# Decoder layer on one core: four edits at the seams between its stages

## The chip, the core and the metric

The kernel runs on one core of a Trainium2 chip. The core has five engines that work beside each other and meet only through semaphores: TensorE (PE in the profile; its weight loads are PEld), VectorE (DVE), ScalarE (ACT), GpSimd (POOL) and SyncE (SP), which here only issues DMAs. The metric is the device time of one execution in microseconds (us).

## The reference, cut to what matters

```
x      : (8, 256, 512)         # 2048 tokens in 16 tiles of 128, two tiles to a batch
x1     = x + attention(layernorm(x))           # 16 heads, 90 of 256 keys kept
q, k, v = layernorm(x1), ctx, ctx              # as 32 heads of 8 channels
x2     = x1 + sum_i conv(k_i * v_j, ssm_kernel_h) * q_i      # per head h, over 512 positions
xn     = layernorm(x2)
probs  = softmax(xn @ Wr + br); top 3 of 12 experts a token; ew = softmax(top 3)
out    = sum_e mask_e * w_e * (relu(xn @ w1[e] + b1[e]) @ w2[e] + b2[e])
phi    = sigmoid(relu(mean_tokens(out) @ Wp1 + bp1) @ Wp2 + bp2)     # one number a batch
result = x2 + out * (1 - 0.8 * (phi > 0.7))
```

## The kernel before, in words

The program is a chain of blocks. In a block each engine has a queue of its own, written by hand, and all of them meet at the block's end before the next block begins.

**attention** (L97) goes over the batches, with the queries, keys and values of the next batch prepared during the scores of this one. The last batch has nothing to prepare. It ends with `evac_n` (L567, L569) on DVE, which puts the normalised, transposed `x1` into `qe`.

**convolution** (L853) goes over 32 heads. For head h, SP fetches `cc` (the context, two buffers) and `toe` (the taps, laid out as a Toeplitz matrix, two buffers; `load_toe` for head h waits for the product of head h-2). POOL multiplies the context with itself into `kv` (L1001, L1005; four buffers). PE multiplies `toe` with `kv` (`convolve`, L1147, 20 records a head), ACT takes the result out (`ye`), and DVE multiplies with q and sums (`contract`, L1237, L1241, L1246). After head 3 POOL also issues a DMA that fills `acc`, 4352 KB in DRAM, with zeros. From head 18 on, and for long after the last head, token tiles go through a tail of their own, one after the other: `sum_t` (PE, L1162), `add_conv` (DVE, statistics too), `inverse_std` (POOL), `normalise` (ACT, L1067), `x_t` (PE, L1171), `evac_x` (ACT). Four tiles at a time then get their router logits: `logits_t` (L1183) walks over the four k blocks and inside that over the four tiles, and the four tiles write to four different groups of 32 output rows; `evac_lt` and `logits` turn the result around, and `take_logits` (DVE, L1266) stores it.

**route** (L1297) works on DVE: softmax and the rank of each expert within a token (L1435 to L1452: 22 comparisons and a reduce over 16 x 12 x 12 numbers), counts, slots, and three one-hot products on PE (L1416) whose sum is turned into the table of gather indices `gidx` (L1525). On ACT the two exponentials (L1369) share a queue with four long conversions of the first expert's weights (`upper`, L1373, which wait for their DMA); the second stands behind `upper(0)`. `lower` (L1431, 128 x 2560) makes the second half of a weight's split on DVE; `lower(0)` stands ahead of the index table, `lower(1)` behind it. POOL then issues the gathers of the first two tiles (L1393). DVE goes on with the scatter indices, the weights of the tiles (`wt`) and the first bias.

**experts** (L1546) goes over 59 tiles of 128 gathered tokens. PE runs, for tile i, `h_t(i)`, `first_product(i+1)`, `x_t(i+2)`, `second_product(i)`; POOL runs `h_lo` (L1699), a gather (L1689), `x_lo`, the bias (L1709) and a scatter that adds the tile to `acc` (L1721). DVE splits the weights of the next expert. `lower(2)` and `lower(3)` are here, L1653. At the end SP waits for the last scatter and loads `acc` into `o` (L1637, eight DMAs of 512 KB).

**finish** adds the two tiles of each batch (L1980), sums over tokens on PE (`ps_pool`, L1945), and computes `phi` in a chain of small steps (ACT `pooled`, PE `ps_pt`, `ps_hid`, `ps_z`, DVE `z`), for four batches and then for the other four. Then DVE combines `o` and `x2` (L1995), and SP stores each batch (L1915).

Of the kernel before, what the change touches and what calls it, by code (L numbers as in the profile page):

```python
# [1 line left out]

# [3 lines left out]
F32 = mybir.dt.float32  # L6
# [33 lines left out]
NKV = 4  # L40
QE = 2 * CH
# [12 lines left out]
NSTAGE = 4  # L54
NPART = 4
# [12 lines left out]
HALVES = 2  # L68
BH = B // HALVES
C_GRP = C_TRASH + 1  # L70
NCONST = C_GRP + 2 * BH - 1

# [24 lines left out]
def attention(nc, xs, cst, x, wqT, wkT, wvT, woT, bq, bk, bv, bo, consts, qe, taps, diag, kpad):  # L97

    with ExitStack() as ctx:
# [13 lines left out]
        bias_q, bias_k, bias_v, bias_o = (sb(n, [P, D]) for n in ("bias_q", "bias_k", "bias_v", "bias_o"))  # L113
# [3 lines left out]
        xn = sb("xn", [P, TPB, D])  # L117
        xh, xl = (sb(n, [P, TPB, KD, P], F32R) for n in ("xT_hi", "xT_lo"))
        xkh, xkl = (sb(n, [P, KD, NK], F32R) for n in ("xkT_hi", "xkT_lo"))
        qkb = sb("qkb", [P, 3, D])  # L120
        rc = sb("rc", [P, D])
        rs = sb("rs", [P, D])
# [53 lines left out]
        dve_step = sem("dve_step")  # L176
# [75 lines left out]
        def _(sp):  # L252
# [23 lines left out]
            sp.wait_ge(pad_out, 16)  # L276

# [105 lines left out]
        def _(pool):  # L383
# [54 lines left out]
            inverse_std(B - 2)  # L438
            inverse_std(B - 1)

        @block.vector
        def _(dve):
# [239 lines left out]
            evac_n(B - 1)  # L682

# [169 lines left out]
def convolution(nc, xs, cst, qe, res, ctx_rev, kpad, prob, wr, br, b1, b1_sb, x2d, xnd, acc):  # L853
# [9 lines left out]
    with ExitStack() as ctx:  # L863
# [5 lines left out]

        NCOL = B * NPAIR  # L870
        toe = sb("toe", [P, 2, D])
        cc = sb("cc", [P, 2, LB * B * CE])
        kv = sb("kv", [P, NKV, LB * NCOL])
# [17 lines left out]
        toe_in = [sem("toe_in0"), sem("toe_in1")]  # L891
        cc_in = [sem("cc_in0"), sem("cc_in1")]
        kv_ready = sem("kv_ready")
# [18 lines left out]
        logit_read = sem("logit_read")  # L912
        xn_out = [sem("xn_out0"), sem("xn_out1")]
# [6 lines left out]
        IN_SUMS, IN_TURNED = 7, 5  # L920

# [24 lines left out]
        def _(sp):  # L946
            def load_toe(h):
                if h > 1:
                    sp.wait_ge(conv_done, h - 1)
                sp.dma_start(toe[:, h % 2], bass.AP(tensor=kpad.tensor, offset=h * KPAD, ap=[[1, P], [1, D]]))\  # L950
                    .then_inc(toe_in[h % 2], 16)

            def load_cc(h):
                if h > 1:
                    sp.wait_ge(kv_ready, h - 1)
                row = h * (P * LB * B * CE)
                sp.dma_start(cc[:, h % 2], bass.AP(tensor=ctx_rev.tensor, offset=row,
                                                   ap=[[LB * B * CE, P], [1, LB * B * CE]])).then_inc(cc_in[h % 2], 16)
# [8 lines left out]
            load_cc(0)  # L967
            load_cc(1)
            load_toe(0)
            load_toe(1)  # L970
            load_cc(2)
# [20 lines left out]
        def _(pool):  # L992
            def multiply(h):
# [3 lines left out]
                if h >= NKV:  # L997
                    pool.wait_ge(conv_done, h - NKV + 1)
                buf = h % NKV
                c = cc[:, h % 2]  # L1000
                nc.gpsimd.tensor_tensor(  # L1001
                    view(kv[:, buf], NEAR, [[NPAIR, LB * B], [1, FAR]]),
                    view(c, 0, [[CE, LB * B], [1, FAR]]),
                    view(c, FAR, [[CE, LB * B], [1, FAR]]), ALU.mult)
                nc.gpsimd.tensor_tensor(  # L1005
                    view(kv[:, buf], 0, [[NPAIR, LB * B], [ND - 1, CH], [1, ND - 1]]),
                    view(c, 0, [[CE, LB * B], [1, CH], [0, ND - 1]]),
                    view(c, 0, [[CE, LB * B], [1, CH], [1, ND - 1]]), ALU.mult).then_inc(kv_ready, 1)
# [12 lines left out]

# [17 lines left out]
        def _(act):  # L1039
# [30 lines left out]
            def evac_x(n):  # L1070
                act.wait_ge(xt_done, n + 1)
                if n >= B:
                    act.wait_ge(lt_done, n // GROUP - 1)
# [1047 lines left out]
```

## Time and profile before

| | us |
|---|---|
| median of three runs | 1499.51 (1496.47 to 1501.6) |
| the profiled execution | 1498.73 |
| its span, first to last instruction | 1497.0 |
| PE busy | 1355.4 (91%) |
| DVE busy | 822.0 |
| POOL busy | 841.7 |
| ACT busy | 699.8 |

The profile is of one execution. Its own time is 1.7 us more than its span, since the span begins with the first instruction. A row of the timeline gives start and duration in us, engine, line, operation, output and inputs, shape, a count where rows were merged, and in brackets the idle time of the engine just before and what ended it. PEclk is the granted TensorE clock as a share of 2.4 GHz: 0.50 is 1.2 GHz.

### The profile page before, as it was taken

The numbers are of one execution on the slowest core, as the hardware profiler recorded it, in microseconds if no ns is written. First come the engines' busy times: TensorE is split into PE (matmuls) and PEld (weight loads), VectorE is DVE, ScalarE is ACT, GpSimd is POOL, SyncE is SP. The second block draws the span as 40 slices with busy tenths as digits, with TensorE's granted clock in tenths as the row PEclk, the third lists the DMA queues.
The fourth block names the chain that finished last, engine by engine and source line by source line (L and its number), as shares of the span: only waits on it lengthen the run. The fifth ranks groups of instructions, "written<-read, shape, count | busy, mean of one in ns | idle before, by whom it ended". The sixth has DMA issues, their size and how long they took to land. (4 is left out here: it accounts for less than half of the span.)

```text
span 1497.0 us, 27687 instructions
## 1 busy us (share of the span) xinstructions
PE 1355.4 (91%) x7832; PEld 1115.5 (75%) x7833; DVE 822.0 (55%) x1167; ACT 699.8 (47%) x1883; POOL 841.7 (56%) x955
## 2 busy tenths in 40 slices
PE   5899998699995259999999999999999999999974
PEld 3777776477774148888888888888888888888861
DVE  6788886489997776547074435547444462000004
ACT  3667666245554324544444454544444444544430
POOL 0466443344564047676677667676767676665630
PEclk9999999899997569999999999999999999999996
DMA  7000000253333426446264435446444443241216
GB/s 267 1 1 0 0 0 2 73 190 99 115 115 140 158 73 160 107 114 164 42 171 105 123 86 131 111 114 167 102 116 97 120 120 69 68 129 28 35 15 231
DMA packets 75463, 148.23 MB, mean 99 GB/s; under 512 B 9056, under 2 KB 13664, under 8 KB 74912
## 3 DMA queue, kind: packets, MB, share of 16 engines
q1 hardware_dynamic: 60384, 110.89, 23.7%
q0 software_dynamic: 14320, 35.40, 11.9%
q10 hardware_dynamic: 720, 1.45, 0.3%
q8 instruction: 21, 0.34, 0.1%
q14 instruction: 18, 0.15, 0.0%
HBM read 115.11 MB, written 32.59 MB: 99 GB/s over the span
## 5 line engine op out<-in xcount | busy, mean ns | idle before, releaser
L1830 PE MATMUL ps_h<-w_hi,xh 128*128 x708 | 247.2, 361 | 1.5 <-ACT xh L1756 1.4
L1831 PE MATMUL ps_h<-w_lo,xh 128*128 x708 | 242.4, 355 | 0.0
L1853 PE MATMUL ps_y<-w_hi,hh 128*128 x590 | 237.1, 402 | 4.4 <-issue 4.4
L1648 DVE TENSOR_TENSOR w_lo<-stage,w_hi 128x512 f32 x220 | 218.3, 992 | 27.0
L1854 PE MATMUL ps_y<-w_lo,hh 128*128 x590 | 232.1, 393 | 0.0
L1709 POOL TENSOR_TENSOR y<-y,b_sb 128x512 f32<-128x512 f32 x58 | 80.2, 1382 | 210.4 <-ACT y L1781 210.4
L1699 POOL TENSOR_TENSOR hl<-h,hh 128x1280 fp32r<-128x1280 f32 x59 | 182.1, 3086 | 16.8 <-ACT hh L1775 16.2
L1762 ACT ACTIVATE h<-ps_h 128x512 f32<-128x512 f32 x177 | 80.6, 527 | 199.4 <-POOL hl L1699 190.6
L1147 PE MATMUL ps_b<-kv,toe 128*128 128x288 f32 x640 | 162.2, 415 | 12.2 <-DMA toe<-kpad 8.7
L1781 ACT ACTIVATE y<-ps_y,wt 128x512 f32<-128x512 f32 x59 | 40.6, 688 | 272.3 <-PE ps_y L1857 272.3
L1835 PE MATMUL ps_h<-w_hi,xl 128*128 x708 | 164.9, 355 | 0.0
L1771 ACT ACTIVATE h<-ps_td,b_now 128x128 f32<-128x128 f32 x590 | 159.0, 392 | 3.8 <-PE ps_td L1843 1.2
L1147 PEld LDWEIGHTS ps_b<-kv,toe 128*128 128x128 f32 x640 | 123.1, 194 | 47.5 <-DMA toe<-kpad 9.6
L1830 PEld LDWEIGHTS ps_h<-w_hi,xh 128*128 128x128 f32 x708 | 133.7, 189 | 22.3 <-issue 2.1
L1831 PEld LDWEIGHTS ps_h<-w_lo,xh 128*128 128x128 f32 x708 | 133.7, 189 | 20.3
L1857 PE MATMUL ps_y<-w_hi,hl 128*128 x590 | 144.9, 392 | 0.0
L1646 DVE CAST w_hi<-stage 128x512 f32 x220 | 137.9, 627 | 5.0 <-DMA stage<-in_wcat 4.5
L1657 DVE TENSOR_TENSOR turn<-wt 128x1 f32<-128x1 f32 x11 | 3.8, 342 | 244.1 <-PE ps_h L1835 244.1
L1835 PEld LDWEIGHTS ps_h<-w_hi,xl 128*128 128x128 f32 x708 | 120.4, 189 | 19.2
L1853 PEld LDWEIGHTS ps_y<-w_hi,hh 128*128 128x128 f32 x590 | 111.5, 189 | 26.8 <-issue 4.6
L1857 PEld LDWEIGHTS ps_y<-w_hi,hl 128*128 128x128 f32 x590 | 110.8, 188 | 24.4
L1854 PEld LDWEIGHTS ps_y<-w_lo,hh 128*128 128x128 f32 x590 | 111.5, 189 | 22.6
(246 smaller groups left out, 2430.1 us busy)
## 6 DMA issues: line engine op xcount, KB each, us to landing
stage<-in_wcat SPq DMA_DIRECT2D x220, 256.0 KB, 3.0
toe<-kpad SPq DMA_DIRECT2D x32, 256.0 KB, 3.4
cc<-in_ctx_rev SPq DMA_DIRECT2D x32, 192.0 KB, 3.5
w_lo<-in_wcat SPq DMA_DIRECT2D x4, 1280.0 KB, 11.8
acc<-added_c POOLq DMA_DIRECT2D x1, 4352.0 KB, 16.7
x2d<-xs SPq DMA_DIRECT2D x16, 256.0 KB, 2.3
xnd<-xn_c SPq DMA_DIRECT2D x16, 256.0 KB, 2.0
w_hi<-x2d SPq DMA_DIRECT2D x2, 2048.0 KB, 12.5
```

Of the source, the lines that this page charges most:

```text
L1147: last = nc.tensor.matmul(view(ps[:], (4 * par + l) * 512, [[SPAN, B], [1, NPAIR]]), toe[:, par, (l - m) * P:(l - m + 1) * P], kv[:, buf, ...
L1646: nc.vector.tensor_copy(hi, stage[:, c % NSTAGE]).then_inc(w_rounded, 1)
L1648: nc.vector.tensor_tensor(lo, stage[:, c % NSTAGE], hi.bitcast(F32), ALU.subtract).then_inc(split_done, 1)
L1699: nc.gpsimd.tensor_tensor(hl[:], h[:], hh[:].bitcast(F32), ALU.subtract).then_inc(hl_ready, 1)
L1762: nc.scalar.activation(h[:, lo:hi], ps_h[:, c, 0:hi - lo], ACT.Copy).then_inc(h_evac, 1)
L1771: last = nc.scalar.activation(h[:, k * P:(k + 1) * P], ps_t[:, k // 4, (k % 4) * P:(k % 4 + 1) * P], ACT.Relu, bias=b1_now[:, k:k + 1])
L1830: nc.tensor.matmul(out, x_hi, part(w_hi, e, k * FF + lo, hi - lo), start=(k == 0), stop=False)
L1831: nc.tensor.matmul(out, x_hi, part(w_lo, e, k * FF + lo, hi - lo), start=False, stop=False)
L1835: last = nc.tensor.matmul(out, xl[:, k * P:(k + 1) * P], part(w_hi, e, k * FF + lo, hi - lo), start=False, stop=(k == KD - 1))
L1853: nc.tensor.matmul(ps_y[:], h_hi, part(w_hi, e, KD * FF + k * D, D), start=(k == 0), stop=False)
L1854: nc.tensor.matmul(ps_y[:], h_hi, part(w_lo, e, KD * FF + k * D, D), start=False, stop=False)
L1857: last = nc.tensor.matmul(ps_y[:], hl[:, k * P:(k + 1) * P], part(w_hi, e, KD * FF + k * D, D), start=False, stop=(k == KF - 1))
```

## The change

Four edits, at four seams.

1. **Attention to convolution.** `cc`, `toe` and `kv` of heads 0 and 1 live in memory that the last batch of attention no longer uses. SP fetches them inside the attention block, after the last query, key and value are turned; POOL makes the two products there, ahead of its last `inverse_std`. `toe` has four buffers instead of two, and `cc` of a head is asked for ahead of its `toe`.
2. **Ranks in the tail.** `logits_t` now works on one tile at a time, with its four k blocks behind each other, and the last four tiles' products stand between the last `x_t`. The softmax and the ranks move from `route` into the convolution: `order(0)` for 12 tiles behind `take_logits(2)`, `order(1)` for 4 behind `take_logits(3)`. In `route` the remaining exponential stands ahead of all four `upper`.
3. **Tables in the experts' stage.** `route` ends with the one-hot products. The index table, the first gathers, `lower(0)`, `lower(1)`, scatter indices, `wt` and the first bias are the first work of `experts`, in this order, with a semaphore `tabs_ready`.
4. **Gate inside the last product.** `finish` is gone. Once the scatter of tile 56 has landed, SP loads `acc` early in four DMAs of 1 MB, into weight memory that is free by then; the scatter of tile 57 waits for them. DVE adds the pairs, PE sums six batches over tokens ahead of `second_product(58)` and two behind it, and sums the last two tiles straight from `y`, with a matrix that says which token belongs to which batch. The chain to `phi` runs once for eight batches. After the last scatter, `o` is loaded as before; each batch is combined as it lands, and SP stores it.

```diff
--- attention: SP, then POOL
+            sp.wait_ge(qkt_done, 3 * B)
+            sp.wait_ge(roped, 3 * B)
+            sp.wait_ge(p_evac, p_qkv(B - 1, 2) + 1)
+            for h in range(AHEAD):
+                fetch_cc(sp, cc, cc_in, ctx_rev, h)
+            for h in range(AHEAD):
+                fetch_toe(sp, toe, toe_in, kpad, h)
...
             inverse_std(B - 2)
+            pool.wait_ge(xt_done, 2 * B)
+            for h in range(AHEAD):
+                pool.wait_ge(cc_in[h], 16)
+                pair_products(nc, cc, kv, h).then_inc(kv_ready, 1)
             inverse_std(B - 1)
--- convolution: SP
             def load_toe(h):
-                if h > 1:
-                    sp.wait_ge(conv_done, h - 1)
+                if h >= NTOE:
+                    sp.wait_ge(conv_done, h - NTOE + 1)
+                fetch_toe(sp, toe, toe_in, kpad, h)
...
-            for h in range(2, SH):
+            for h in range(NTOE, SH):
+                load_cc(h)
                 load_toe(h)
-                if h + 1 < SH:
-                    load_cc(h + 1)
--- convolution: ACT, PE, DVE
             for n in range(12, NT):
+                if n == NT - 2:
+                    exp(0)
...
-                    for m in range(GROUP):
-                        last = nc.tensor.matmul(lt[m * HD:(m + 1) * HD, 0:P], wr_sb[:, k],
-                                                xT[:, (g % 2) * GROUP + m, k * P:(k + 1) * P],
-                                                start=(k == 0), stop=(k == KD - 1))
+                    last = nc.tensor.matmul(lt[m * HD:(m + 1) * HD, 0:P], wr_sb[:, k],
+                                            xT[:, n % B, k * P:(k + 1) * P], start=(k == 0), stop=(k == KD - 1))
                 last.then_inc(lt_done, 1)
+
+            def four_logits_t(g):
+                for n in range(GROUP * g, GROUP * (g + 1)):
+                    logits_t(n)
...
             for n in range(13, NT):
                 x_t(n)
-            logits_t(3)
+                logits_t(n - 1)
+            logits_t(NT - 1)
             logits(3)
...
             take_logits(2)
+            order(0)
             take_logits(3)
-            dve.wait_ge(logit_read, NT // GROUP)
+            order(1)
--- route: ACT
-            exp(0)
-            upper(0)
-            exp(1)
-            for q in range(1, NPART):
+            act.wait_ge(exp_in, 3)
+            nc.scalar.activation(ex[:], ex[:], ACT.Exp).then_inc(exp_out, 1)
+            for q in range(NPART):
                 upper(q)
--- experts: DVE at its beginning
+            v.tensor_copy(gidx[:], tok_).then_inc(tabs_ready, 1)
+            dve.wait_ge(gi_ready, 2)
+            lower(0)
+            lower(1)
+            note(v.tensor_scalar(to_, tok_, trash, None, ALU.subtract))
...
+            v.tensor_reduce(wt[:], tile_w, AX_X, ALU.add).then_inc(tabs_ready, 1)
+            dve.wait_ge(b2_in, 16)
+            v.tensor_scalar(b2_sb[:, 0], b2_sb[:, 0], wexp[:, 0:1], None, ALU.mult).then_inc(b2_ready, 1)
+            dve.wait_ge(xl_ready, 2)
--- experts: SP at its end
+            sp.wait_ge(split_done, E * NCHUNK)
+            sp.wait_ge(h_done, 3 * NTILE + 1)
+            sp.wait_ge(added, 16 * (NTILE - LATE))
+            for i in range(B // 2):
...
+                             sums[:, rows * i:rows * (i + 1)]).then_inc(early_in[i], 16)
             sp.wait_ge(added, 16 * NTILE)
...
+            for b in range(B):
+                sp.wait_ge(gated, TPB * (b + 1))
+                sp.dma_start(dst[:, TPB * b:TPB * (b + 1)], o[:, TPB * b:TPB * (b + 1)]).then_inc(stored, 16)
--- experts: DVE, POOL, PE at the end
+            for b in range(B):
+                dve.wait_ge(early_in[b // 2], 16)
+                pair = early(b)
+                nc.vector.tensor_tensor(pair[:, 0], pair[:, 0], pair[:, 1], ALU.add).then_inc(paired, 1)
...
+            for b in range(B):
+                dve.wait_ge(o_in[b], 16)
+                for t in range(TPB * b, TPB * (b + 1)):
+                    nc.vector.scalar_tensor_tensor(o[:, t], o[:, t], z[:, b:b + 1], x2[:, t], ALU.mult, ALU.add)\
+                        .then_inc(gated, 1)
...
+                if isinstance(i, int) and i == NTILE - LATE:
+                    for done in early_in:
+                        pool.wait_ge(done, 16)
...
+            def pool_early(b):
+                pe.wait_ge(paired, b + 3)
+                for k in range(KD):
+                    last = nc.tensor.matmul(ps_pool[:, k * B + b:k * B + b + 1], early(b)[:, 0, k * P:(k + 1) * P],
+                                            ones, start=True, stop=True)
+                return last
...
                 if w1_next:
                     first_product(i + 1, expert_of(i + 1), False)
+                else:
+                    pe.wait_ge(paired, 2)
+                    for b in range(POOL_FIRST):
+                        pool_early(b)
...
+            for b in range(POOL_FIRST, B):
+                last = pool_early(b)
+            last.then_inc(gate_pe, 1)
+            pe.wait_ge(small_in, 16 * len(end_small))
+            for n in range(LATE):
+                pool_late(n)
+            gate_of()
```

## Rows read from the trace of the kernel before

**Rows 1.** Windows: busy us by engine, PEclk, DMA share, GB/s.
```profile
470.00:472.00 2.00, 2.00 (x31) 1.57 (x34) 1.29 (x2) 1.12 (x2) 0.00 (x0) 0.50 0.44 166
...
560.00:1440.00 880.00, 880.00 (x4605) 747.77 (x4604) 355.12 (x463) 412.50 (x1029) 595.23 (x680) 1.00 0.43 106
```
**Rows 2.** Timeline from attention to the first heads, and `cc`'s landing.
```profile
274.77 0.69 DVE L569 COPY qe<-bank 128x512 f32<-128x512 f32 x1 [2.26 <-PE bank L699]
275.75 0.35 SPq L957 DMA_DIRECT2D cc<-in_ctx_rev  x1
281.13 22.15 PE L1147 MATMUL ps_b<-kv,toe 128*128 128x288 f32 x80 [6.40 <-DMA toe<-kpad]
...
290.83 1.52 DVE L1237 TENSOR_TENSOR prod<-ye,qx 128x1280 f32<-128x1280 f32 x1 [15.38 <-ACT ye L1057]
314.52 1.52 DVE L1237 TENSOR_TENSOR prod<-ye,qx 128x1280 f32<-128x1280 f32 x1 [4.38 <-ACT ye L1057]
DMA to landing us min/median/max: 2.4/3.5/8.7
```
**Rows 3.** Timeline of PE and DVE in the tail and the first part of route.
```profile
447.99 5.02 PE L1147 MATMUL ps_b<-kv,toe 128*128 128x288 f32 x20
470.57 1.94 PE L1183 MATMUL ps_b<-xT_c,wr_sb 128*32 128x128 f32 x32
491.86 0.21 DVE L1266 TENSOR_TENSOR prob<-ps_b,br_sb 128x48 f32<-128x48 f32 x1 [6.77 <-PE ps_b L1192]
492.63 0.35 DVE L1435 TENSOR_REDUCE col<-prob 128x16 f32<-128x192 f32 x1 [0.56 <-PEq L863]
494.87 3.82 DVE L1448 TENSOR_TENSOR work<-prob 128x176 f32<-128x176 f32 x22
501.32 0.36 DVE L1453 TENSOR_TENSOR ex<-prob,col 128x192 f32<-128x192 f32 x1
503.55 0.36 DVE L1457 SCALAR_TENSOR_TENSOR ex<-rank,ex 128x192 f32<-128x192 f32 x1 [1.16 <-ACT ex L1369]
```
**Rows 4.** Timeline around the first gathers, and their landing (L1393).
```profile
531.88 0.19 DVE L1525 CAST gidx<-tile_f 128x59 uint32<-128x59 f32 x1
532.74 3.64 POOL L1393 DMA_INDIRECT xg<-xnd,gi  x1 [0.29 <-POOL gi L1390]
541.23 1.09 PE L1815 MATMUL ps_xd<-cst,xg 128*128 128x128 f32 x4 [11.02 <-ACTq L1748]
544.90 5.56 DVE L1653 TENSOR_TENSOR w_lo<-w_lo,w_hi 128x2560 fp32r<-128x2560 f32 x2 [4.67 <-POOL xl L1695]
545.01 2.77 POOL L1683 TENSOR_TENSOR tick<-wt 128x1 f32<-128x1 f32 x1
DMA to landing us min/median/max: 3.6/4.9/6.1
```
**Rows 5.** Timeline of the end; landing of `o`'s loads; one window of DMA.
```profile
1430.20 1.61 POOL L1721 DMA_INDIRECT acc<-y,si  x1 [2.11 <-issue]
1446.16 0.50 PE L1853 MATMUL ps_y<-w_hi,hh 128*128 x1 [4.39 <-issue]
1457.31 1.57 POOL L1721 DMA_INDIRECT acc<-y,si  x1 [8.32 <-issue]
1462.06 3.99 SPq L1637 DMA_DIRECT2D w_lo<-acc  x8
...
DMA to landing us min/median/max: 3.6/7.4/11.0
...
1469.00:1471.00 2.00, 2.00 (x4) 0.35 (x3) 0.81 (x2) 0.00 (x0) 0.00 (x0) 0.60 1.05 386
...
1480.09 14.09 SPq L1915 DMA_DIRECT2D out<-g_sb  x8
1482.47 0.59 ACT L1924 ACTIVATE pooled<-ps_pool 4x512 f32<-4x512 f32 x1 [4.67 <-PE ps_pool L1945]
1488.40 5.39 DVE L1995 SCALAR_TENSOR_TENSOR g_sb<-w_lo,z,w_hi 128x512 f32<-128x512 f32 x8
```

More of the change, by code:

```diff
@@ L94, in do, with attention @@
         self.eng.wait_ge(self.sem, self.base + self.n)
-def attention(nc, xs, cst, x, wqT, wkT, wvT, woT, bq, bk, bv, bo, consts, qe, taps, diag, kpad):
+def attention(nc, xs, cst, x, wqT, wkT, wvT, woT, bq, bk, bv, bo, consts, qe, taps, diag, kpad, ctx_rev, front, ahead, dve_step, moved):
     with ExitStack() as ctx:
@@ L112, in attention @@
         WQ_, WK_, WV_, WO_ = range(4)
-        bias_q, bias_k, bias_v, bias_o = (sb(n, [P, D]) for n in ("bias_q", "bias_k", "bias_v", "bias_o"))
+        xn = front[:, 0:TPB * D].rearrange("p (t d) -> p t d", t=TPB)
+        rc, rs = (front[:, (TPB + i) * D:(TPB + i + 1) * D] for i in range(2))
+        qkb = front[:, (TPB + 2) * D:(TPB + 5) * D].rearrange("p (j d) -> p j d", j=3)
+        bias_q, bias_k, bias_v = (front[:, (TPB + 5 + i) * D:(TPB + 6 + i) * D] for i in range(3))
+        bias_o = sb("bias_o", [P, D])
+        toe, cc, kv, toe_in, cc_in, kv_ready = ahead
         stats = sb("stats", [P, TPB, 6])
@@ L682, in _ @@
             evac_n(B - 1)
+            moved(tail)
         @block.tensor
@@ L868, in sem @@
             return ctx.enter_context(nc.semaphore(name))
+        prob, rank, col = ranked
+        ex = sb("ex_c", [P, NT, E])
+        work = sb("work_c", [P, NT * E * E])
         NCOL = B * NPAIR
-        toe = sb("toe", [P, 2, D])
-        cc = sb("cc", [P, 2, LB * B * CE])
-        kv = sb("kv", [P, NKV, LB * NCOL])
+        toe, cc, kv, toe_in, cc_in, kv_ready = ahead
+        toe = toe + [sb(f"toe{i}", [P, D])[:] for i in range(len(toe), NTOE)]
+        kv = kv + [sb(f"kv{i}", [P, LB * NCOL])[:] for i in range(len(kv), NKV)]
         ye = sb("ye", [P, 2, LB * B * YE])
@@ L1025, in _ @@
             pool.wait_ge(zeroed, 1)
-            for h in range(SH):
+            for h in range(AHEAD, SH):
                 multiply(h)
@@ L1283, in _ @@
             take_logits(2)
+            order(0)
             take_logits(3)
[L1285 removed]
+            order(1)
+            moved(steps)
 def q_tile(qe, b, t):
@@ L1546, in experts @@
+            moved(steps)
 def experts(nc, cst, w_hi, w_lo, stage, stage_in, split_done, wcat, b2, b2_sb, b2_in, b2_ready, b1_sb, xnd, x2d, x2,
-            x2_in, acc, first, end, tabs):
+            x2_in, acc, first, end, gate, out, tabs, book, dve_step, moved):
     gidx, sidx, wt, eid, tstart_i, wexp = tabs
     gi, xg, gi_ready, g_in = first
+    tile_f, cnt, ps_t = book
     o, o_in, end_small, small_in = end
@@ L1800, in _ @@
                 tile(i, i % 2, i + 1 < NTILE, i + 2 < NTILE)
+            act.wait_ge(gate_pe, POOLED)
+            nc.scalar.activation(pooled[:], ps_pool, ACT.Copy, scale=1.0 / S).then_inc(gate_act, 1)
+            act.wait_ge(gate_pe, HIDDEN)
+            for c in range(KP):
+                last = nc.scalar.activation(hid[:, c], ps_hid[:, c * B:(c + 1) * B], ACT.Relu, bias=bp1_sb[:, c:c + 1])
+            last.then_inc(gate_act, 1)
+            act.wait_ge(gate_dve, 2)
+            nc.scalar.activation(z[:], z[:], ACT.Exp, scale=-1.0).then_inc(gate_act, 1)
         @block.tensor
@@ L2007, in decoder_layer @@
+            for b in range(POOL_FIRST, B):
+                last = pool_early(b)
+            last.then_inc(gate_pe, 1)
+            pe.wait_ge(small_in, 16 * len(end_small))
+            for n in range(LATE):
+                pool_late(n)
+            gate_of()
 def decoder_layer(nc, out, **a):
```

488 lines of the change are left out of this document (230 added, 258 removed).

## Prediction

> **What bounds the kernel now.** I read the windows by stage first, then the timeline of each engine at every seam. From 560 to 1440 us PE is busy in all 880 us at full clock [rows 1]. No edit touches this stretch, so it is carried along unchanged: what the front gains or loses arrives at the end in full. In the convolution DVE bounds: its three instructions on a head follow each other with no idle time, but for two waits, 15.38 us before the first head and 4.38 us before the fifth [rows 2]. In the tail no engine is full, and a tile goes from PE to DVE, POOL, ACT and back to PE, so that each step's delay is the next one's. In route DVE runs alone, so its busy time is the stage's time. At the end, after the last scatter (1457.31), come one after the other: its landing (SP goes on at 1462.06), the load of `acc`, two gate chains, and the stores [rows 5].
>
> **Edit 1, heads 0 and 1 fetched in the last batch.** DVE's last copy of attention ends at 275.46 and the new block's first work is at 275.75; PE starts its first product only at 281.13, on `toe` [rows 2]. With `toe`, `cc` and `kv` there, PE can start at about 275.8. Gain 5.3. What is late next is DVE's first `contract`, which follows PE by 9.7 us (290.83 less 281.13): PE still comes out of a sparse stretch, so I let head 0 take as long as before. SP's new DMAs stand behind nothing that SP has to do in that block; POOL's two products stand ahead of its last `inverse_std`, in a wait of 18 us that POOL has there, and cost nothing. Without that cover they would cost their own 5 us at most.
>
> The 4.38 us ahead of head 4 come when the zero fill of `acc` shares the DMA engines with `toe` and `cc`; their worst landing is 8.7 us against a median of 3.5 [rows 2]. `toe` is now asked for four heads ahead instead of two, some 19 us, and `cc` goes ahead of it. DVE's step is 4.85 us a head, so a `cc` asked for behind POOL's product of head h-2 has two steps less that product's own 2.35, 7.3 us, until POOL wants it, and some 2.7 us more until DVE would notice. 10 is over 8.7, so I take the stall as gone: 4.4. Bounds: all of it, or 1 us left by each of two late fetches, 2.4. Edit 1: 9.7 (7.5 to 10.5).
>
> **Edit 2, ranks in the tail.** DVE idles 6.77 us ahead of the last `take_logits` (485.09 to 491.86), then needs 8.69 us in route from the first maximum (492.63) to the finished ranks (501.32) [rows 3]. Split in two, the element work is the same and the fixed cost is paid twice. A 48-element instruction takes 0.21 us and a 192-element one 0.35 [rows 3], 1 ns an element; the 22 comparisons over 2112 elements take 3.82, of which 1.8 are then fixed. So 12 tiles cost 8.69 - 1.4 = 7.3 us (a quarter of the elements less: 0.55 in the comparisons, 0.6 in the reduce, 0.25 in the five others), and 4 tiles 4.5. In place of 8.69 behind the last logits there are 0.5 of overhang and 4.5: a gain of 3.7 if the tail itself is no slower.
>
> It is slower, I think. Before, a group of logits is 16 products, 32 records, in 1.94 us at half clock [rows 1, 3]: 61 ns a record. A convolution record of 288 columns takes 0.25 us at full clock [rows 3], so 128 columns alone would be 112 ns at full and 223 at half clock. The old order thus ran nearly four records side by side, one for each group of 32 output rows. The new order puts the four k blocks of one tile behind each other, into the same rows; only the last record of a tile can run beside the first of the next. Four tiles are then 13 steps of 0.22 us, 2.9 us at full clock and 5.8 at half, in place of about 1.0 and 1.94. The Trainium skill's "TensorE: Matmul & The Clock Gate", Part 3: Packing small matmuls, speaks against this edit: small products run concurrently when their outputs start in different groups of 32 partitions, measured there at 2.38 times for three, and 3.07 for four that differ in their input rows; by the latter, as an estimate, a group takes 1.94 x 3.07 = 6.0 us at half clock, and edit 2 comes out 0.2 us worse at most than by the rows.
>
> Group 0 hides in PE's idle time. Group 1 starts at 470.57, ahead of `sum_t(10)`, for which DVE waits. In the trace PE is at half clock in 470 to 472 [rows 1] and back at full from about 474 on; with 3.4 us at half and 1.1 at full clock the group ends 2.5 later than it did, and the following transposes then run at full clock: `add_conv(10)` is 1.95 late. Group 2 starts as soon as it may, and delays `sum_t(15)` by another 0.45. `order(0)` and with it the ranks slip by 2.4. The last group gains nothing: DVE is still in `order(0)` when its logits arrive. Net 3.7 - 2.4 = 1.3. Bounds for the slip: 0 (side by side as before) and 7.5 (half clock throughout both groups).
>
> In route DVE waits 1.16 us for the second exponential behind `upper(0)` [rows 3]; now it stands ahead and is done when DVE needs it: 1.1. The first weights' loads and conversions, 20 us long, start 7 us later with route and are needed some 30 us after that: nothing. Edit 2: 2.4 (range -2.7, a loss, to 4.8).
>
> **Edit 3, tables in the experts' stage.** From the table's end (531.88 + 0.19 = 532.07) to the first transposition (541.23) are 9.16 us [rows 4]: lower(1), scatter indices, `wt`, the bias, then the block's end. The first gather lands 6.1 us after its issue at 532.74 [rows 4], at 538.8. Without the block's end PE would wait for the gather alone. When does it land now? POOL's first issue took 3.64 us; the other lands 3.6 after its issue. DVE's 128 x 2560 instruction blocks POOL: POOL's `tick`, one element, started at 545.01 under `lower(2)` and took 2.77, until that one ended, while `lower(3)` followed with no gap (5.56 for two) [rows 4]. So POOL gets through in the seam between two. Now `lower(0)` and `lower(1)` stand behind the table: `lower(0)` from +0.47 to +3.25, the issue done by +4.15, landing 2.5 later at +6.65, PE at +6.7. Gain 9.16 - 6.7 = 2.5. The table itself comes at the same place: `lower(0)` no longer stands ahead of it, but a block's end (0.56 [rows 3]) does. The tables that are moved run under PE's first product, 14 us long; POOL's `x_lo(0)` may wait 0.9 for one of their instructions, and is not needed for 3.5. Bounds: POOL not let in until +6.03, landing +9.4, a loss of 0.3; or not blocked at all, first gather landed 3.6 after its issue at +0.67, PE at +4.3, gain 4.9. On the latter the Trainium skill has a rule, in "SBUF — State Buffer", Who interferes with whom: a two-input DVE instruction takes only the read side of the port pair it shares with GpSimd, while descriptors need the write side. By it the issue would not wait; the trace does not agree, 3.64 us against 1 unhindered, and I go by the row.
>
> **Edit 4, gate inside the last product.** Early loads start when scatter 56 has landed. Scatter 58 was issued at 1457.31 and SP went on 4.75 later; so 1430.20 + 4.75 = 1434.95 [rows 5]. 4 MB need as long as the loads of `o` did: first 512 KB after 3.6, then about 1.35 each. The third MB, batches 4 and 5, is there at about 1445.7; two additions and eight small products later, 1447.8 or so, `second_product(58)` can start, against 1446.16 [rows 5]. It is late by 1.9 (bounds: 0, and 4 if the third MB comes 2 later). The scatter of tile 57 goes from 1443.6 to about 1449 and `h_lo(58)` behind it in POOL's queue ends near 1453; PE wants it for its last third, then at 1454: hidden by 1 us. What the scatter is late by costs nothing, as the last scatter comes 8 later.
>
> The gate: from the last pooled sum (1482.47) to the factors (1488.40) are 6 us [rows 5]; with the late rows and eight batches I take 8.5 after the last product's end, some 1465, before the first part of `o` can be there (1462.06 + 1.9 + 3.6 = 1467.6). Hidden, by 2.
>
> So the end is loads and stores. In the load the DMA engines are full at 386 GB/s [rows 5]. The eight stores are asked for while the loads still run: 8.39 MB at 390 GB/s are 21.5 us. From SP's 1462.06 + 1.9: 2.3 until data flows, 21.5, 1.5 of stragglers (the last load lands 11.0 after its issue at 1465.6, 1.5 after the rate would have it), 0.4 to the end: 1489.6 against 1497.0. Edit 4: 7.4. Bounds: 5 if the product is 4 late; 12 if stores flow beside the loads at no cost (combine of the last batch 1.35, then 2.8 until the store is there).
>
> **Sum.** 9.7 + 2.4 + 2.5 + 7.4 = 22.0. The profiled execution is 1498.73, 0.8 under the median of 1499.51: 1476.7 and 1477.5. I predict 1477.
>
> **Rivals.** (a) *The tail eats the ranks*: half clock throughout, edit 2 loses 2.7; 1482. For it: PE's clock is at 0.50 around group 1; against: it rises soon after. (b) *The early reads hold the last tile*: 5 us more; 1482. For it: PE waits for 3 of 4 MB. (c) *Stores run beside the loads*: 1472. Against: the share of 1.05. (d) *The zero fill stalls a head anyway*, since it now comes 5 us earlier, closer to `cc` 5 and 6: 1481. (e) *The gather is not let in*, +6.03 for want of a seam: 1480. (h) *The gather is never blocked*, issued at +0.67 and landed 3.6 later: 1475. For it nothing in rows 4, where both long instructions of DVE held POOL. That is what the rule of the Trainium skill's "SBUF — State Buffer" above would do. (f) *The other side, slower than before*: `second_product(58)` now depends on DRAM. It decides if the third early MB lands later than about 1468, 22 us after my estimate; with reads that took 11.0 at worst in eight I see no reason. (g) *Edit 1 does not do what it says*, if another engine holds head 0 (1482).
>
> **Chances.** Forecast 0.48 (its own range 1473 to 1481), a 0.12, b 0.10, c 0.10, d 0.08, e 0.04, h 0.03, g 0.02, f and no change 0.03. The measurement tells 0.3%, 4.5 us, from no change; all but f lie beyond it. Faster 0.95, same 0.03, slower 0.02. Two rivals together reach 1487, all of the good bounds 1466; range 1468 to 1486.
>
> **What the changed profile would show.** PE's first convolution product at most 0.5 us behind the block's first work; no DVE idle over 1 us from head 1 to 17; `logits_t` as 8 records a tile in about 0.9 us at full clock; route's DVE beginning with the subtraction, no wait at L1457; first transposition 6.7 us behind the table; PE's `pool_early` broken by waits for DMA; DMA share near 1 from the first load of `o` to the end. Wrong it would be if `logits_t` kept its 61 ns a record at half clock, if the third early MB is after 1447 on the old clock, or if stores end within 4 us of the last combine.

## The result, and the profile after

| | us |
|---|---|
| kernel before, 20 runs | 1498.45 (1495.42 to 1501.68) |
| changed kernel, 20 runs | 1493.27 (1489.19 to 1496.94) |
| ratio | 0.9959 (0.995 to 0.9967) |
| profiled execution, span | 1495.83, 1494.1 |

The change makes the kernel 0.4% faster, some 5 us of the 22 that were forecast; 1493 lies outside the range. To see where the rest went, both traces are cut at the same events. First the rows of the kernel before that stand nowhere yet: DVE's last reduce of the convolution, and PE's second product (`ps_y`) of tile 0, of a tile in the middle with the transpositions (`ps_td`) behind it, and of tile 56, and the transpositions of tile 58.

```profile
462.27 2.29 DVE L1246 TENSOR_REDUCE res<-prod 128x256 f32<-128x2048 f32 x1
562.60 0.48 PE L1853 MATMUL ps_y<-w_hi,hh 128*128 x1
700.24 0.48 PE L1853 MATMUL ps_y<-w_hi,hh 128*128 x1
707.21 1.25 PE L1843 MATMUL ps_td<-cst,h 128*128 128x128 f32 x10
1418.71 0.48 PE L1853 MATMUL ps_y<-w_hi,hh 128*128 x1
1440.51 1.25 PE L1843 MATMUL ps_td<-cst,h 128*128 128x128 f32 x10
```

The changed kernel from the end of attention to the gathers, beside [rows 2 to 4]: PE's first head, DVE's first and fifth `contract`, the last reduce, the second group of router products, the third `take_logits`, the first instruction on the finished ranks, then the table, `lower(0)` and `lower(1)`, the first gather and the first transposition.

```profile
277.77 0.69 DVE L584 COPY qe<-bank 128x512 f32<-128x512 f32 x1 [2.62 <-PE bank L715]
278.94 11.37 PE L1185 MATMUL ps_b<-front 128*128 128x288 f32 x37 [1.21 <-PEq L103]
288.28 1.52 DVE L1280 TENSOR_TENSOR prod<-ye,qx 128x1280 f32<-128x1280 f32 x1 [9.81 <-ACT ye L1087]
307.72 2.04 DVE L1280 TENSOR_TENSOR prod<-ye,qx 128x1280 f32<-128x1280 f32 x1
455.69 2.29 DVE L1289 TENSOR_REDUCE res<-prod 128x256 f32<-128x2048 f32 x1
463.99 4.14 PE L1222 MATMUL ps_b<-xT_c,wr_sb 128*32 128x128 f32 x32
482.05 0.17 DVE L1333 TENSOR_TENSOR prob<-ps_b,br_sb 128x48 f32<-128x48 f32 x1
494.71 0.36 DVE L1473 TENSOR_TENSOR ex<-prob,col 128x192 f32<-128x192 f32 x1 [0.56 <-PEq L905]
495.69 0.35 DVE L1477 SCALAR_TENSOR_TENSOR ex<-rank,ex 128x192 f32<-128x192 f32 x1
523.53 0.19 DVE L1705 CAST gidx<-stage 128x59 uint32<-128x59 f32 x1
524.21 5.56 DVE L1691 TENSOR_TENSOR w_lo<-w_lo,w_hi 128x2560 fp32r<-128x2560 f32 x2 [0.49 <-POOL gi L1849]
524.39 3.66 POOL L1852 DMA_INDIRECT xg<-xnd,gi  x1 [0.29 <-POOL gi L1849]
530.50 1.11 PE L1947 MATMUL ps_xd<-cst,xg 128*128 128x128 f32 x4 [8.17 <-DMA xg<-xnd,gi]
```

The changed kernel in the experts' stage, at the same places, and the window of [rows 1].

```profile
550.96 0.48 PE L1985 MATMUL ps_y<-w_hi,hh 128*128 x1
706.42 0.48 PE L1985 MATMUL ps_y<-w_hi,hh 128*128 x1
713.51 1.25 PE L1975 MATMUL ps_td<-cst,h 128*128 128x128 f32 x10
1421.57 0.48 PE L1985 MATMUL ps_y<-w_hi,hh 128*128 x1
...
560.00:1440.00 880.00, 880.00 (x4527) 737.32 (x4527) 338.87 (x458) 408.67 (x1021) 586.05 (x673) 1.00 0.42 105
```

The end of the changed kernel, beside [rows 5]: the transpositions of tile 58, the sums over tokens of batches 4 and 5 (`ps_xd`), the last second product, the last scatter, the loads of `o`, the first combines, and one window of the loads.

```profile
1443.76 1.25 PE L1975 MATMUL ps_td<-cst,h 128*128 128x128 f32 x10
1449.73 3.55 PE L1996 MATMUL ps_xd<-cst,w_hi 128*128 128x1 f32 x16
1453.15 0.77 PE L1985 MATMUL ps_y<-w_hi,hh 128*128 x1
1464.79 1.57 POOL L1835 DMA_INDIRECT acc<-y,si  x1 [7.91 <-DVE y L1758]
1469.72 3.99 SPq L1671 DMA_DIRECT2D w_lo<-acc  x8
1473.97 6.71 DVE L1783 SCALAR_TENSOR_TENSOR w_lo<-w_lo,xf,w_hi 128x512 f32<-128x512 f32 x10
...
1474.00:1476.00 2.00, 0.00 (x0) 0.00 (x0) 2.00 (x4) 0.00 (x0) 0.00 (x0) 0.50 1.05 396
```

Differences between neighbouring events, from these rows and those of before:

| from ... to | before | after | gain | forecast |
|---|---|---|---|---|
| start ... last copy into `qe` | 274.77 | 277.77 | -3.0 | 0 |
| ... last reduce of the convolution | 187.50 | 177.92 | 9.6 | 9.7 |
| ... ranks used (`ex<-prob,col`) | 39.05 | 39.02 | 0.0 | 1.3 |
| ... table (`gidx`) | 30.56 | 28.82 | 1.7 | 1.1 |
| ... first transposition | 9.35 | 6.97 | 2.4 | 2.5 |
| ... second product of tile 0 | 21.37 | 20.46 | 0.9 | 0 |
| ... second product of tile 56 | 856.11 | 870.61 | **-14.5** | 0 |
| ... end of the span | 78.3 | 72.5 | 5.8 | 7.4 |

The seventh line is the one that matters. PE is busy without a gap and at full clock there, before and after, and its instructions are the same; but in 880 us it gets through 4527 records (a record is one entry of PE in the trace) instead of 4605 [rows 1]. The 30 records of one second product take 7.09 us from the first to the transpositions behind them (706.42 to 713.51) where they took 6.97 (700.24 to 707.21). Each record of 512 columns follows the one before after 233 ns instead of 229.

### The profile page after: what moved, and what is told of

It is laid out like the page before. It is cut to its first block, busy times and chain, and to the rows that moved or that the text cites. A ratio compares the mean times of both kernels' runs of the same rounds, so it can differ in the third digit from the quotient of the medians.

```text
span 1494.1 us, 27777 instructions
## 1 busy us (share of the span) xinstructions
PE 1379.5 (92%) x7868; PEld 1135.9 (76%) x7869; DVE 819.8 (55%) x1197; ACT 698.1 (47%) x1878; POOL 842.6 (56%) x955
## 4 chain that ended last, share of the span: by engine, by line
PE 62%; DMA 2%; DVE 0%; SPq 0%; issue 0%; ACT 0%; DVEq 0%; POOL 0%; POOLq 0%
PE ps_h L1962 9%; PE ps_h L1967 9%; PE ps_h L1963 9%; PE ps_y L1985 9%; PE ps_y L1986 9%; PE ps_y L1989 9%; PE ps_td L1975 4%; PE ps_xd L1947 2%; DMA w_lo<-acc 1%; PE ps_xd L1996 0%; DMA xg<-xnd,gi 0%; DMA acc<-y,si 0%; DVE w_lo L1783 0%; SPq L1671 0%; DVE w_lo L1752 0%
## 5 line engine op out<-in xcount | busy, mean ns | idle before, releaser
L1962 PE MATMUL ps_h<-w_hi,xh 128*128 x708 | 251.5, 367 | 1.5 <-ACT xh L1878 1.4
L1687 DVE TENSOR_TENSOR w_lo<-stage,w_hi 128x512 f32 x220 | 226.6, 1030 | 28.6 <-DVE w_hi L1685 2.9
L1986 PEld LDWEIGHTS ps_y<-w_lo,hh 128*128 128x128 f32 x590 | 111.3, 189 | 24.8
L1685 DVE CAST w_hi<-stage 128x512 f32 x220 | 126.5, 575 | 5.2 <-DMA stage<-in_wcat 4.3
L1835 POOL DMA_INDIRECT acc<-y,si x59 | 101.1, 1714 | 29.4 <-issue 14.9
## 6 DMA issues: line engine op xcount, KB each, us to landing
acc<-added_c POOLq DMA_DIRECT2D x1, 4352.0 KB, 17.4
```

Source lines behind the costliest of these rows:

```text
L1685: nc.vector.tensor_copy(hi, stage[:, c % NSTAGE]).then_inc(w_rounded, 1)
L1687: nc.vector.tensor_tensor(lo, stage[:, c % NSTAGE], hi.bitcast(F32), ALU.subtract).then_inc(split_done, 1)
L1835: pool.indirect_dma_start(acc, bass.IndirectOffsetOnAxis(ap=si[:, par:par + 1], axis=0), y[:, par], None, compute_op=ALU.add).then_inc(add ...
L1962: nc.tensor.matmul(out, x_hi, part(w_hi, e, k * FF + lo, hi - lo), start=(k == 0), stop=False)
L1986: nc.tensor.matmul(ps_y[:], h_hi, part(w_lo, e, KD * FF + k * D, D), start=False, stop=False)
```

## The experiments

What differs for PE in that stage is where its operands lie. For each product PE loads one operand (`xh`, `xl`, `hh` or `hl`) and streams the other past it (`w_hi` or `w_lo`). The changed kernel keeps `rank` (16 x 12 numbers, 768 bytes a partition) and `col` (2 x 16, 128 bytes) from the tail to route, and allocates them ahead of `xs`. All that is later allocated at the place of `xs`, the operands `xh`, `xl`, `hh`, `hl` of the experts' stage among them, moves by 896 bytes. The weights `w_hi` and `w_lo` are allocated from the other end of the memory and stay:

```diff
-            prob = sb(mid, "prob", [P, NT, E])
+            ranked = (sb(mid, "prob", [P, NT, E]), sb(mid, "rank", [P, NT, E]), sb(mid, "col", [P, 2, NT]))
```

**1. Move them on to 1024 bytes.**

```diff
+            sb(mid, "pad", [P, 32])
```

> The changed kernel with 128 unused bytes a partition behind col, so that xh, h, hh and hl of the experts' stage lie 1024 bytes behind their place in the kernel before instead of 896; nothing else is edited. From the first second product of tile 0 to that of tile 56 the kernel before needs 856.1 us (562.60 to 1418.71) and the changed one 870.6 (550.96 to 1421.57), PE being busy without a gap in both: a 512-column product follows the last one after 229 ns on average there and after 233 here. Theory 'place': the step hangs on where the stationary operands lie; with the old alignment the stretch is back at 856 to 858 us and the time at 1479 to 1481. Rival 'phase or company': the step is set by something else (how PE comes into the stage, or what the other engines and the DMAs do beside it); the stretch stays at 870 to 871 and the time at 1493.

Measured: 1477.91 us, ratio to before 0.9858 (0.9843 to 0.9873). The stretch is back:

```profile
549.82 0.48 PE L1985 MATMUL ps_y<-w_hi,hh 128*128 x1
1405.88 0.48 PE L1985 MATMUL ps_y<-w_hi,hh 128*128 x1
```

856.06 us. 128 unused bytes give back all that the stretch had lost, and the time is within 1 us of the 1477 forecast for the change.

**2. Move those of the kernel before.**

```diff
             prob = sb(mid, "prob", [P, NT, E])
+            sb(mid, "pad", [P, 224])
```

> The kernel before with 896 unused bytes a partition behind prob, which is where the changed kernel keeps rank and col; nothing else is edited, and the operands of the expert products lie where they lie in the changed kernel. Theory 'place': the stretch from tile 0 to tile 56 grows from 856 to 870 us and the time from 1498.5 to 1512 or 1513. Rival 'phase or company': 856 us and 1498.5, as nothing but addresses differs.

Measured: 1515.35 us, ratio 1.0101 (1.0085 to 1.0116).

```profile
565.06 0.48 PE L1853 MATMUL ps_y<-w_hi,hh 128*128 x1
1435.66 0.48 PE L1853 MATMUL ps_y<-w_hi,hh 128*128 x1
```

870.60 us. Theory "place" holds in both directions; no instruction of the four edits takes part in the loss, since this kernel has none of them. The interval is 12.7 to 17.4 us and holds the 14.5.

**3. The pair products out of attention.** The first line of the table was the second thing to explain.

```diff
--- attention, POOL
-            pool.wait_ge(xt_done, 2 * B)
-            for h in range(AHEAD):
-                pool.wait_ge(cc_in[h], 16)
-                pair_products(nc, cc, kv, h).then_inc(kv_ready, 1)
--- convolution, POOL, first in its queue
+            for h in range(AHEAD):
+                multiply(h)
```

> The changed kernel with POOL's pair products of heads 0 and 1 moved out of the attention block to the beginning of POOL's queue in the convolution; the early fetches stay. Theory 'POOL in DVE's way': the products hold DVE's normalise (2.71 us for two instead of 1.00) and by that the end of attention, whose last copy into qe starts at 277.8 instead of 274.8; without them it is back at 274.8 to 275.1, PE's first convolution product comes 3 us behind the block's first work, and the time is the same or up to 1 us shorter. Rival 'clock': the 3.0 us come from PE, whose products at 254 and 266 us ran at half clock in the changed kernel's profile and at full clock before; normalise is back at 1.00, the end of attention need not be (whichever clock is granted), and the products in the convolution cost 2.5 to 3 us: 1496.

Measured: 1495.75 us, ratio 0.9978 (0.9969 to 0.9986), 2.5 us above the changed kernel, as the rival had it (1496) and not the theory.

```profile
249.99 0.99 DVE L575 TENSOR_SCALAR xn<-xs,mv,rstd 128x512 f32<-128x512 f32 x2
273.59 0.69 DVE L580 COPY qe<-bank 128x512 f32<-128x512 f32 x1 [2.62 <-PE bank L711]
277.05 12.90 PE L1183 MATMUL ps_b<-front 128*128 128x288 f32 x40 [3.49 <-POOL front L885]
```

The products do hold DVE's normalise (2.71 us with them, 0.99 without). But from there to the last copy into `qe` it is 21.2 us in the sixth experiment and 24.8 in the ninth, with the same attention code, products included, 23.6 here without them and 21.8 before. The end of attention lies between 271.85 and 278.91 us in the 14 profiles of this study, in no order that follows the edits. The clock granted to PE goes with it in part: from 0 to 90 us it is 0.96 here and in the fourth experiment, whose normalise comes 3 to 4 us earlier than in the changed kernel, and 0.92 in the ninth, the latest of those with this attention; but at 0.94 the last copy starts anywhere from 271.85 (the sixth) to 277.77 us (the changed kernel), with 274.77 before. The 11 profiles with the products in attention average 275.5, the three without them 275.8. So the -3.0 is scatter, as far as these profiles can tell, and no effect of the change is shown.

What the early products are worth is less certain. PE waits 3.5 us behind the end of attention without them and 1.2 with them, 2.3 less; by the first instruction on the ranks 1.2 of that are left (218.13 us after the last copy into `qe` here, 216.94 in the changed kernel). The medians differ by 2.5.

**4. The router's products packed as before.**

```diff
-                for n in range(GROUP * g, GROUP * (g + 1)):
-                    logits_t(n)
...
+                for k in range(KD):
+                    for m in range(GROUP):
+                        last = nc.tensor.matmul(lt[m * HD:(m + 1) * HD, 0:P], wr_sb[:, k],
+                                                xT[:, (GROUP * g + m) % B, k * P:(k + 1) * P],
+                                                start=(k == 0), stop=(k == KD - 1))
+                last.then_inc(lt_done, GROUP)
```

> The changed kernel with the old order of the router's small products for groups 0 to 2 (k outside, the four tiles inside); the last four tiles stay one by one. Theory 'side by side': in the old order four records run beside each other; groups 0, 1, 2 take 1.1, 1.9 and 1.1 us instead of 3.43, 4.14 and 3.22, the last take_logits comes 2 to 4 us earlier against the last contraction of the convolution (31.5 us behind it in the changed kernel, 27.3 before), and the time is 2 to 4 us shorter, 1489 to 1491. Rival 'hidden': the groups stand in idle time of PE, or order(0) on DVE ends last whatever PE does; less than 1 us.

Measured: 1489.89 us, ratio 0.9942 (0.9926 to 0.9957), 3.4 us under the changed kernel.

```profile
450.74 2.29 DVE L1299 TENSOR_REDUCE res<-prod 128x256 f32<-128x2048 f32 x1
459.03 1.94 PE L1235 MATMUL ps_b<-xT_c,wr_sb 128*32 128x128 f32 x32
473.35 0.17 DVE L1343 TENSOR_TENSOR prob<-ps_b,br_sb 128x48 f32<-128x48 f32 x1
486.02 0.36 DVE L1483 TENSOR_TENSOR ex<-prob,col 128x192 f32<-128x192 f32 x1 [0.56 <-PEq L905]
```

Group 1 takes 1.94 us again, as in [rows 3], instead of 4.14. The third `take_logits` stands 22.6 us behind the last reduce, as before (484.91 less 462.27), instead of 26.4, and the ranks come 3.7 earlier (35.28 instead of 39.02). So the old order does run the products side by side, and the new one cost edit 2 all that moving the ranks could have won.

**5. A place of its own for each operand.** From here the question was what about the place counts.

```diff
+        sb("gap0", [P, 8])
         xh = sb("xh", [P, KD * P], F32R)
+        sb("gap1", [P, 8])
         xl = sb("xl", [P, KD * P], F32R)
...
+        sb("gap2", [P, 8])
         hh = sb("hh", [P, FF], F32R)
+        sb("gap3", [P, 40])
         hl = sb("hl", [P, FF], F32R)
```

> The changed kernel with unused bytes between the small tiles of the experts' stage, so that each stationary operand has a place of its own modulo 256: xh 64, xl 96, hh 128, hl 32 (before: all 160; changed kernel: all 32; the weights are at 224 in all). Only the steps from product to product are read. Theory 'bit 7' (each operand's own place, its upper or lower 128 bytes of 256): the ten pairs with hh step by 229 ns as before, all with xh, xl and hl by 233 as in the changed kernel. Rival 'distance' (the place of the stationary operand relative to the weights, 64 bytes before them is good): none is at the old distance, all step by 233 or by a third value. Rival 'line of 64 bytes': xh and hh, at its beginning, step by less than 229, as nothing then straddles a line; by 213 at best, which the same products of 512 columns reach nowhere yet.

Measured: 1494.87 in one run; a second product takes 7.08 us, the first 7.09. None is as fast as before, `hh` in the upper half of 256 bytes neither, so "bit 7" falls; being at the beginning of a 64-byte line doesn't help either. The steps are irregular (228 to 238 ns), perhaps because operands at different places follow each other; that is not shown. The run agrees with "distance", but doesn't show it.

**6. The weights moved after the operands.**

```diff
+                late.enter_context(nc.sbuf_tensor("pad_w", [P, 32], F32, side="right"))
                 w_hi = late.enter_context(nc.sbuf_tensor("w_hi", [P, 2, WS], F32R, side="right"))
```

> The changed kernel with the weights w_hi and w_lo (and stage, b2, xg below them) 128 bytes lower, at 96 modulo 256 instead of 224; xh, xl, hh and hl stay where the changed kernel has them, at 32. Theory 'distance': stationary and moving operand again lie 64 bytes apart as in the kernel before, and the stretch from tile 0 to tile 56 is back at 856 us. Rival 'own place': only the stationary operand's address counts, and the stretch stays at 870.6.

Measured: 1476.12 in one run, and

```profile
546.18 0.48 PE L1985 MATMUL ps_y<-w_hi,hh 128*128 x1
1402.23 0.48 PE L1985 MATMUL ps_y<-w_hi,hh 128*128 x1
```

856.05 us, with `xh` and `hh` where the changed kernel has them. Moving the weights (and `stage`, `b2_sb`, `gi` and `xg`, which lie below them) does what moving the other operand did in experiment 1. So it is the distance between the operand that PE loads and the one that it streams, and not the place of either.

**7. Padding and packing together.** The edits of 1 and 4.

> The changed kernel with the 128 unused bytes of the first experiment and the packed router products of the fourth. If the two gains are independent (15 us in the experts' stage, 3.7 us between the last contraction and the first total): 1474 to 1475. If the ranks in the tail were hidden behind something else once the experts run faster: 1478.

Measured: 1473.13 us, ratio 0.983 (0.9812 to 0.9847). The two gains add up within the interval: 1493.27 less 15.4 and 3.4 is 1474.5.

**8. Four batches ahead of the last product.**

```diff
-POOL_FIRST = 6
+POOL_FIRST = 4
```

> The previous kernel with four instead of six batches summed ahead of second_product(58). In the changed kernel's profile that product starts 9.4 us after the end of second_product(57) (5.6 before), and 3.4 of these are the 16 records of batches 4 and 5 at half clock. Theory 'early reads hold the last tile': without them it starts 3 to 3.5 us earlier, the last scatter and the loads of o too, and the gate, later by the records that moved behind the product (1.8 to 3.4 us), is hidden under the loads: 1471 to 1472. Rival 'gate': the gate already ends only when the first part of o lands, so it comes after it now and the end does not move, or by less than 1 us: 1474.

Measured: 1472.02 us, ratio 0.9817 (0.9801 to 0.9832).

```profile
1422.28 1.25 PE L1985 MATMUL ps_td<-cst,h 128*128 128x128 f32 x10
1427.89 0.79 PE L1995 MATMUL ps_y<-w_hi,hh 128*128 x1 [0.68 <-issue]
1435.24 2.57 PE L1999 MATMUL ps_y<-w_hi,hl 128*128 x10 [1.09 <-POOL hl L1820]
1440.23 1.57 POOL L1845 DMA_INDIRECT acc<-y,si  x1 [4.92 <-DVE y L1768]
```

The product starts 5.6 us behind the transpositions, as before, against 8.6 in experiment 7. A new wait takes part of it back: PE waits 1.09 us for `hl`, which stands in POOL's queue behind the scatter of tile 57, and that for the early reads. The last scatter is 1.9 us nearer (18.0 us behind the transpositions, 19.8 in experiment 7), the time 1.1 lower, which the intervals don't separate. The first combine is 2.4 us later against the scatter, and that costs next to nothing: 29.5 us from the scatter to the end, 29.3 in experiment 7.

**9 and 10. Other distances.** The edit of 5 with other gaps (numbers of 4 bytes): 40 in front of `xh` and 8 in front of `hh`, then 56 and 40.

> The changed kernel with unused bytes that put xh and xl at 192 modulo 256 and hh and hl at 224; the weights stay at 224. Distance, moving operand less stationary operand modulo 256: 32 in the first product, 0 in the second (64 in the kernel before, 192 in the changed one). Only the steps are read. Theory 'one good distance': 64 alone gives 229 ns, and both products step by 233 here. Rival 'a conflict in some distances': 64 is the middle of what is free, and the step falls to 229 or, at a distance still freer, towards 213 ns, what 512 columns take at 2.4 columns a ns.

> The changed kernel with unused bytes that put xh and xl at 0 modulo 256 (distance 224 to the weights) and hh and hl at 160 modulo 256 but 928 modulo 1024 (distance 64 modulo 256 as in the kernel before, 64 modulo 512 and 1024 instead of 320). Theory 'modulo 256': the second product steps by 229 ns, the first by 233, unless 224 is a good distance too. Rival 'a longer period': the second product steps by 233, since its distance differs from that of before modulo 512.

Measured in one run each: 1484.97 and 1485.96. Of experiment 9, then of 10, a second product, its transpositions, a first product (`ps_h`) and what follows it (`ps_xd`):

```profile
705.26 0.48 PE L1987 MATMUL ps_y<-w_hi,hh 128*128 x1
712.19 1.25 PE L1977 MATMUL ps_td<-cst,h 128*128 128x128 f32 x10
713.20 0.48 PE L1964 MATMUL ps_h<-w_hi,xh 128*128 x1
720.28 0.60 PE L1949 MATMUL ps_xd<-cst,xg 128*128 128x128 f32 x4
```

```profile
702.49 0.48 PE L1987 MATMUL ps_y<-w_hi,hh 128*128 x1
709.46 1.25 PE L1977 MATMUL ps_td<-cst,h 128*128 128x128 f32 x10
710.47 0.48 PE L1964 MATMUL ps_h<-w_hi,xh 128*128 x1
717.56 0.60 PE L1949 MATMUL ps_xd<-cst,xg 128*128 128x128 f32 x4
```

Distance 0: 6.93 us for a second product, steps of 227 ns. Distance 32: 7.08 for a first product. In experiment 10 the second product needs 6.97, as at the old place, with a distance that is the same modulo 256 and another modulo 512: of the two periods it is 256. Distance 224: 7.09. Neither reading of experiment 9 holds as it was put: 64 is not the only good distance, and the step at distance 0 falls by 2 ns, not towards 213.

**11 and 12. Distance 0 for both products,** at two places: experiment 8 with 192 unused bytes behind `col` instead of 128; then 160, and the weights 32 bytes lower.

> The kernel of the eighth experiment (packed router products, four batches ahead of the last product) with 192 unused bytes behind col instead of 128: xh, xl, hh and hl at 224 modulo 256, the same place as the weights, distance 0. In the ninth experiment the second product alone was at distance 0: 6.93 us from its first to its last step instead of 6.97, settled steps of 227 ns instead of 229. Theory 'distance 0 is best': both products gain, 0.035 us a tile and product, 2 to 4 us over 58 tiles; the stretch from tile 0 to tile 56 takes 852 to 854 us and the time is 1468 to 1470. Rival 'the other product spoiled it': the 227 came from the mixture in that kernel; the stretch stays at 856 and the time at 1472.

> The same with distance 0 as well, but stationary operands and weights all at 192 modulo 256, a multiple of 64, where they have been at an odd multiple of 32 in every kernel so far but for parts of the fifth, ninth and tenth. Theory 'only the distance counts': as the previous kernel, 852 to 854 us. Rival 'the line counts too': with neither operand straddling a line of 64 bytes the steps fall below 227 ns, at best to 213, which would make the stretch up to 50 us shorter.

Measured: 1473.03 us, ratio 0.9818 (0.98 to 0.9835), and 1470.65, ratio 0.9812 (0.9796 to 0.9827). The stretch of experiment 11 is

```profile
547.47 0.48 PE L1995 MATMUL ps_y<-w_hi,hh 128*128 x1
1402.78 0.48 PE L1995 MATMUL ps_y<-w_hi,hh 128*128 x1
```

855.31 us, and 855.87 in the last one (545.61 to 1401.48), against 856.05. The second product gains 0.06 us a tile in experiment 11 (6.90), the first loses 0.05 (7.00), since its products of 256 columns now step by 120 ns instead of 113. Distance 0 is worth under 1 us here, where 2 to 4 were expected, and the line of 64 bytes nothing. Experiments 7, 8, 11 and 12 beat both kernels, by 1.7 to 1.9% the one before, and their intervals don't tell them apart.

## Why the prediction was wrong

**The step that failed** is the first: "No edit touches this stretch, so it is carried along unchanged". No instruction was edited there, but two tiles kept from one stage to the next moved PE's operands by 896 bytes, and 856.11 us became 870.61. With that put right by 128 bytes, the same four edits give 1477.91 where 1477 was forecast. That it comes so near is in part luck: in that profile the ranks bring nothing of the 1.3 us forecast and attention ends 1.8 later than before, while the table and the first product bring 1.7 that were not forecast. The prediction weighed instructions, queues and waits, and not allocations; no rival was of this kind. The Trainium skill's "TensorE: Matmul & The Clock Gate", section "Step-by-step: what each phase is for", says that loading the next weights doesn't take read bandwidth from the running product, as PE reads through two independent ports. From that alone one would not expect the distance between the two operands to count; in experiments 1, 2 and 6 it takes or gives back 14.5 us, and the measurement decides.

**Edit 1** came out as worked out: 9.6 of 9.7. PE starts 1.17 us behind the last copy into `qe` (6.36 before), DVE's first `contract` follows 9.3 later, and of the 4.38 us ahead of head 4 nothing is left but an instruction that takes 0.5 longer. The pair products were costed at nothing for POOL's wait alone. They hold DVE's normalise by 1.7 us; a cost at the end isn't shown.

**Edit 2**: the direction was right and a term was mis-sized, the slip of `order(0)`, 2.4 forecast and 3.7 measured (26.36 less 22.64, from the last reduce to the third `take_logits`). Group 1 ran at nearly the forecast 4.5 us (4.14), but by two misses that cancel: PE was at half clock for almost all of it (0.56 granted from 464 to 468.1, where 1.1 us at full clock had been forecast), and the 32 records took less than the 5.8 worked out for half clock. It left 1.7 of the slip. Group 2 was put at 0.45 and left the other 2, as PE was partly at half clock again (0.72 from 474 to 480, against 1.00 from 480 to 484 before). Together they ate the 3.7 of the ranks whole. Group 0, hidden as forecast, took 3.43 us instead of 1.11, 3.1 times, but at 0.69 of the clock from 449 to 453 where the kernel before had 0.94 (455 to 457.1); group 1, near half clock in both, took 2.1 times as long (4.14 and 1.94). The Trainium skill's "TensorE: Matmul & The Clock Gate", Part 3: Packing small matmuls, has 3.07 for four, from which the prediction estimated 6.0 us for a group; the trace at like clocks stays below both. The exponential gave 1.2, with 1.1 forecast.

**Edit 3**: 2.4 of 2.5. POOL's issue took 3.66 us again under two long DVE instructions and came through behind the first. The rule of the Trainium skill's "SBUF — State Buffer", Who interferes with whom, by which, as the prediction used it, the issue would not have waited, doesn't agree with this row either. A further 0.5 in the table's own chain and 0.9 in the first product, six records at half clock instead of twelve, were not forecast.

**Edit 4**: 5.8 of 7.4, and 7.3 in experiment 1 (1476.81 less 1405.88 is 70.93). `second_product(58)` is late by 3.74 (9.39 us behind the transpositions instead of 5.65), not by 1.9: batches 4 and 5 are 16 records of 0.21 us at half clock, where I had put two additions and all their products at 2.1. The gate isn't hidden by 2 in this profile: the first combine starts at 1473.97, 0.7 after the first 512 KB of `o` can have landed (1469.72 and 3.5, the shortest landing). In experiments 1 and 7 it is, as DVE waits 1.55 and 2.03 us for `o` there. Loads and stores take 24.3 us from SP's first load to the end instead of the 25.6 forecast, the DMA engines being full (1.05). Two misses of opposite sign leave the sum near, which is luck.

Of the rivals, (a) and (b) came true in part: the tail ate the gain of the ranks, 1.3 us more than forecast, and the early reads hold the last product 1.8 us longer than forecast, not 5. (c), (e), (g) and (h) did not happen, and (d) is the 0.5 us above.

## What to carry to other kernels

A stage that no edit touches is carried along unchanged only if its operands stay where they are: read a diff's allocations as well, and count a busy engine's records per microsecond before and after, as a step that grew by 2% shows in no wait. Where PE bounds with 4-byte operands, note the distance from the streamed to the loaded operand and try it with a few unused bytes. A chain of seams can be summed as here, but each instruction that is put on PE between stages is best costed at half clock, as the traces here had it (0.56 in group 1, 0.50 in the sums of batches 4 and 5).

## What the runs showed of the hardware

The step of products with 4-byte operands (fp32r), 512 columns by 128, hangs on the distance (streamed less loaded operand, modulo 256): 64 gives 229 ns, 192 gives 233, 0 gives 227; a first or second product at 32 or 224 takes 7.08 to 7.09 us, as at 192. Why is open. The distance isn't all, either: in the first tiles of the stage the products of 256 columns sometimes step the other way, by 114 ns in tile 0 of the changed kernel, as at the good distance, and by 118 in tile 0 of the kernel before, as at the bad one; that is open too.

The times of one kernel scatter by 6 to 8 us (the two ranges at the top). The end of attention alone, which differs by 7 between the profiles, would be enough for that.
